# Wider value products and unrolled loops in an attention and expert kernel on one core

## The chip, the cores and the metric

The kernel runs on one core of one Trainium2 chip. The metric is the device time of a run in microseconds (us), from the first to the last instruction with what lies around it; lower is better. Engines are named as in the profile: PE (TensorE), DVE (VectorE), ACT (ScalarE), POOL (GpSimd), SP (SyncE, here the queue of DMAs).

## The reference

Input x has 64 sequences of 64 positions with 128 features, in float32; ctx is a second input of that shape. What is computed, cut to what matters:

```python
# 16 heads of 8 features; every projection is 128 x 128
def mha(xq, xkv, w, mask):
    q, k, v = (heads(a @ w_ + b_) for ...)
    scores = einsum('bhqd,bhkd->bhqk', q, k) / sqrt(8)
    out = einsum('bhqk,bhkd->bhqd', softmax(where(mask == 0, NEG, scores)), v)
    return out @ wo + bo

x = layernorm(x + mha(x, x, self_weights, causal_mask))      # attention 0
x = layernorm(x + mha(x, ctx, cross_weights, padding_mask))  # attention 1
x = layernorm(x + relu(x @ w1 + b1) @ w2 + b2)
# second block: pre-norm
n = ln1(x)
p = softmax(mean_over_positions(n) @ rw1 + rb1)              # 2 attentions, mixed per sequence
x = x + sum_m p[m] * mha_m(n, n)                             # attentions 2 and 3, no mask
n = ln2(x)
# 8 experts, the best 2 per sequence, 128 -> 256 -> 128, gelu
x = x + sum_e weight[e] * (gelu(n @ fw1[e]) @ fw2[e])
```

The kernel follows this with small differences of place (residuals and layer norms are folded into neighbouring steps). All 8 experts are computed for every sequence and weighted, with 0 for those not chosen.

## The kernel before

**Tiling.** The 64 sequences are cut into groups of 8 (512 rows). Two groups, called sets 0 and 1, are in work at a time, and a loop of 4 iterations (`NIT`) covers all eight. Every engine has its own copy of that loop (`with pe.Fori(0, NIT) as it:` on PE, L1273; likewise `sp`, `pool`, `act`, `dve`), and in it each goes through the same Python list `order`, written by `schedule()`, and emits its part of every unit. The loop runs on the chip: its body exists once in the program, `it` is a register, and the values that semaphores are waited for (`it * per_step + n`) are worked out by register instructions ahead of a wait. Behind the loop stands `end`, the experts' work of the last group of set 1.

**Attention.** There are 8 attentions for each iteration (`CORES`: set and which of the four), each with 4 pairs of sequences, so 32 pairs in an iteration and 128 in all. A pair n passes through these units, in a pipeline over three slots `psS[n % 3]` of two PSUM banks each:

- S (`S_`, L1169): PE multiplies queries and keys into 128 x 512 scores, twice for a pair (one per sequence), with a mask product after it in attentions 0 and 1 (L1172, L1175). DVE takes maxima into `rmax` (L918).
- T (L1183): PE transposes the maxima, DVE reduces them into `m` (`m2` in the code, L937), POOL spreads them into `dd` (L625).
- H (L1188): PE subtracts the maxima from the scores in PSUM; ACT takes the exponential of the pair's 128 x 1024 into `pr` (L711).
- W (`W_`, L1200): PE multiplies probabilities and values: 8 products, each with its own 128 x 128 piece of `pr` as weights and 36 columns of `vb` as the moving side (2 halves x 2 heads x 9, the ninth column being ones, so that the row sum comes with the product). In float32 each product is recorded as two matmuls and two weight loads. The outputs lie side by side in the first bank of the slot (`VB * c + 36 * t`, with `VB` = 144).
- N (`N_`, L944 and L949): DVE takes the reciprocal of the sums into `rd` and multiplies into `on`.
- O (L1212): PE transposes `on` into `psT`, ACT copies it into `o2` (`o` in the profile, L722). The slot is free when `normed` is reached.

A period of the pipeline is laid out by `period()` as: T of the pair before, N of the one before that, S's first half, O, H, S's second half, W. Between these stand side units (`place`): projections, norms (`hat`, L878), turns (L1127), feed-forward (L1233, L1239), experts (L1258 and L1264), the mixing (L1221) and the routing (L1248). All engines follow the same list; an engine waits only by semaphores.

**Around the loop's return.** The last unit of the body is an expert's second product (L1264); the first ones of the next iteration are experts' first products (L1258) on PE and statistics of the next group (L844) on DVE.

Of the kernel before, what the change touches and what calls it, by code (L numbers as in the profile page):

```python
# [12 lines left out]
P = 128  # L13
B, S, D = 64, 64, 128
H, DK = 16, 8
GB = 8
NS = 2
NIT = B // GB // NS
# [4 lines left out]
NJJ = HALF // 2  # L23
VW = DK + 1
VB = H * VW
# [5 lines left out]
ADD, SUB, MUL = ALU.add, ALU.subtract, ALU.mult  # L31
# [4 lines left out]
SPREAD = (2, 3, 4)  # L36
NP = NPAIR * len(CORES)
NSLOT = 3
OUTSIDE = (1, 2, 3)
EPS = (1e-5,) * 5 + (1e-6,) * 2  # L40
GAINS = (2, 2, 2, 0, 0, 0, 0)
# [210 lines left out]
def build(nc, x, ctx_in, mask_sa, mask_ca, w, out):  # L252
# [8 lines left out]
    with ExitStack() as stack:  # L261
# [94 lines left out]
        rd = sb("rd", [P, 2, 32])  # L356
# [111 lines left out]
        @block.sync  # L468
        def _(sp):
            nonlocal uses  # L470
            uses = step_uses

            def fetch(s, group):

                rows = bass.ts(group, T)
                sp.dma_start(xt[s][:, :, :], x_rows[rows, :].rearrange(tiles, p=P)).then_inc(x_in[s].sem, 16)
                sp.dma_start(ct[s][:, :, :], ctx_rows[rows, :].rearrange(tiles, p=P)).then_inc(ctx_ready[s].sem, 16)

            def fetch_mask(s, group):

                sp.dma_start(pm_int[:, :], pm_rows[:, bass.ts(group, T)].broadcast_to([P, T]))\
                    .then_inc(pm_in[s].sem, 16)

            sp.dma_start(m_int[:, :], mask_sa).then_inc(mask_in.sem, 16)
            fetch(0, 0)
            fetch_mask(0, 0)
            for dst, src in early:
                sp.dma_start(dst, src).then_inc(cst_in.sem, 16)  # L488
            for s in primed:
                sp.sem_inc(s, 1)  # L490
            for dst, src in late:
                sp.dma_start(dst, src).then_inc(late_in.sem, 16)

            def q(it, s, a):

                k = core_of[s, a]
                sp.wait_ge(*out_of(it, ("q", s, a)))
                sp.nop(nofuse=True)
                sp.wait_ge(*done(it, scored, 2 * NPAIR * (k - 1)))
                for j in range(HALF):  # L500
                    r = slice(2 * DK * j, 2 * DK * (j + 1))
                    c = slice(2 * P if k in SPREAD else 0, T)
                    sp.dma_start(qd[k % 2][r, j, c], qt[k % 2][r, c]).then_inc(qd_in[k % 2].sem, 16)

            def fin_(it, s, _):

                rows = bass.ts(NIT + it - 1 if s else it, T)
                sp.wait_ge(*done(it, fin_ready[s], 1))
                sp.nop(nofuse=True)
                sp.dma_start(out_rows[rows, :].rearrange(tiles, p=P), acc[s][:, :, :]).then_inc(stored[s].sem, 16)  # L510

            with sp.Fori(0, NIT) as it:
                sp.wait_ge(*done(it, x1_steps[1], 0))
                sp.nop(nofuse=True)
                fetch(1, NIT + it)
                sp.wait_ge(*done(it, pm_ready[0], 4))
                sp.nop(nofuse=True)
                fetch_mask(1, NIT + it)
                for unit, s, arg, _ in order:
                    if unit == "q":  # L520
                        q(it, s, arg)
                    if unit == "fin":
                        fin_(it, s, arg)
                    if unit == "fetch":

                        sp.wait_ge(*done(it, x1_steps[0], NT))
                        sp.nop(nofuse=True)
                        fetch(0, it + 1)
                        fetch_mask(0, it + 1)
            uses = end_uses  # L530
            for unit, s, arg, _ in end:
                if unit == "fin":
                    fin_(NIT, s, arg)
            for s in range(NS):
                sp.wait_ge(*done(NIT, stored[s], 16 * s))
# [6 lines left out]
        def _(pool):  # L542
# [6 lines left out]
            n = len(fills)  # L549
# [87 lines left out]
                pool.wait_ge(late_in.sem, N_LATE)  # L637

            mine = {"late": late_, "stats": stats_, "gain": gain, "spread": spread_, "T": T_, "fin": fin_}
            with pool.Fori(0, NIT) as it:  # L640
                for unit, s, arg, _ in order:
                    if unit in mine:
                        mine[unit](it, s, arg)
# [7 lines left out]
        def _(act):  # L651
# [105 lines left out]
            def late_(it, s, _):  # L757
# [1 line left out]

            mine = {"late": late_, "turn": turn, "q": q, "k": k_, "v": v, "H": H_, "O": O_,  # L760
                    "h": h, "mean": mean, "logits": logits, "eh": eh}
            with act.Fori(0, NIT) as it:
                for unit, s, arg, _ in order:
                    if unit in mine:
                        mine[unit](it, s, arg)
# [7 lines left out]
        def _(dve):  # L773
# [165 lines left out]

            def N_(it, _, n):  # L940

                o = psS[n % NSLOT][:, 0:2 * VB].rearrange("p (c j v) -> p c j v", j=2, v=VW)
                dve.wait_ge(*done(it, pved, n + 1))
                dve.reciprocal(rd[:, n % 2, :], o[:, :, :, DK]).then_inc(inverted.sem, 1)  # L944
                dve.wait_ge(*done(it, inverted, n + 1))
                dve.wait_ge(*done(it, o_ps, n - 1))
                for jj in range(2):
                    r = slice(64 * jj, 64 * jj + 64)
                    dve.tensor_tensor(  # L949
                        out=on[r, n % 2, :, :].rearrange("p b (c d) -> p (b c) d", d=DK), in0=o[r, :, jj, 0:DK],  # L950
                        in1=rd[r, n % 2, :].rearrange("p (c j) -> p c j", j=2)[:, :, jj].unsqueeze(2)
                        .broadcast_to([64, 16, DK]), op=MUL).then_inc(normed.sem, 1)

            def wo_(it, s, a):

# [112 lines left out]
            def late_(it, s, _):  # L1068
# [2 lines left out]
            mine = {"late": late_, "stats": stats_, "shift": shift, "norm": norm_, "spread": spread_, "q": q, "k": k_,  # L1071
                    "S": S_, "T": T_, "N": N_, "wo": wo_, "fo": fo, "mix": mix, "mean": mean, "logits": logits,
                    "probs": probs, "select": select, "init": init, "eo": eo}
            with dve.Fori(0, NIT) as it:
                for unit, s, arg, _ in order:
                    if unit in mine:
                        mine[unit](it, s, arg)
# [7 lines left out]
        def _(pe):  # L1085
# [106 lines left out]
            def W_(it, _, n):  # L1192
                k, i = divmod(n, NPAIR)
                s, a = CORES[k]
                if i == 0:
                    pe.wait_ge(*out_of(it, ("v", s, a)))
                pe.wait_ge(*done(it, exped, n + 1))
                for c in range(2):
                    for t in range(NJJ):
                        last = pe.matmul(psS[n % NSLOT][:, VB * c + 36 * t:VB * c + 36 * t + 36],  # L1200
                                         pr[:, n % 2, c, P * t:P * t + P],
                                         vb[k % 3][:, 2 * i + c, :, 2 * t:2 * t + 2, :]
                                         .rearrange("p g j v -> p g (j v)"), start=True, stop=True)
                last.then_inc(pved.sem, 1)

            def O_(it, _, n, maxima):
# [61 lines left out]
            def late_(it, s, _):  # L1268
# [1 line left out]

            mine = {"late": late_, "turn": turn, "q": q, "k": k_, "v": v, "H": H_, "W": W_, "wo": wo_, "mix": mix,
                    "h": h, "fo": fo, "logits": logits, "eh": eh, "eo": eo}
            with pe.Fori(0, NIT) as it:  # L1273
                maxima = outputs = 0
                for place, (unit, s, arg, _) in enumerate(order):
                    if unit == "S":
                        S_(it, s, arg, uses.after[place])
# [42 lines left out]
```

## Time and profile before

| what | value |
|---|---|
| runs of the kernel | 1412.74 us median of 3 (1409.7 to 1421.33) |
| the profiled execution | 1426.83 us |
| its span, first to last instruction | 1425.1 us |
| mean granted TensorE clock in it | 0.927 |
| instructions in it | 20685 |

The profile is of one execution. PE means matmuls, PEld the loads of weights, which overlap them. A line is that of the kernel before. "Granted clock" (PEclk) is the share of TensorE's full clock in a stretch: it has two levels, 1.0 (2.4 GHz) and 0.5 (1.2 GHz), and a number between them is a mean over a stretch. "Issue" is idle time for which the profile shows no cause.

### The profile page before, as it was taken

How to read it: one execution, taken by the hardware profiler on the slowest of the kernel's cores; microseconds unless marked ns; L12 is line 12 of the kernel's file. 1: busy time of each engine (PE TensorE's matmuls, PEld its weight loads, DVE VectorE, ACT ScalarE, POOL GpSimd, SP SyncE). 2: the span in 40 equal slices, each digit the busy share in tenths (PEclk: the TensorE clock that was granted, in tenths of full speed). 3: DMA queues.
4: the chain of work that ended last, by engine and by line, in shares of the span. 5: the costliest groups of instructions: out<-in, count | busy, mean ns of one | idle time of the engine just before them, and what ended most of it. 6: DMA issues, size and time to landing. Idle time of an engine off the chain costs nothing.

```text
span 1425.1 us, 20685 instructions
## 1 busy us (share of the span) xinstructions
PE 1226.4 (86%) x6063; PEld 747.0 (52%) x6063; DVE 755.9 (53%) x2400; ACT 498.5 (35%) x879; POOL 318.8 (22%) x292
## 2 busy tenths in 40 slices
PE   0898878889899897889989887888989989788998
PEld 0454455556555454555655445555555545455566
DVE  0466455554655536664456655555465554666443
ACT  0333233333333233342433323333334323334252
POOL 4123322110123313211022332211012331321100
PEclk9999998987999999896999999898799999989699
DMA  4100001000010001000010000100000000100000
GB/s 129 49 9 4 4 9 34 8 8 1 25 23 4 5 1 36 13 9 1 1 39 8 5 4 9 34 8 9 1 26 22 4 5 1 38 12 9 1 1 15
DMA packets 33896, 22.17 MB, mean 16 GB/s; under 512 B 9200, under 2 KB 29424, under 8 KB 33776
## 3 DMA queue, kind: packets, MB, share of 16 engines
q1 hardware_dynamic: 33776, 20.70, 5.5%
q8 instruction: 59, 0.97, 0.3%
q14 instruction: 61, 0.50, 0.1%
HBM read 11.51 MB, written 2.36 MB: 10 GB/s over the span
## 4 chain that ended last, share of the span: by engine, by line
PE 62%; issue 15%; DVE 13%; POOL 4%; ACT 2%; SPq 2%; DMA 1%; DVEq 0%; POOLq 0%; ACTq 0%
PE psS L1200 15%; PE psS L1169 11%; PE psS L1264 5%; PE psS L1258 5%; PE psS L1188 4%; PE psT L1212 3%; PE psG L1221 2%; PE psG L1144 2%; PE psS L1239 2%; DVE on L949 2%; DVE rd L944 2%; PE psG L1258 2%; DVE hat L878 2%; DVE m L937 2%; SPq L488 1%
## 5 line engine op out<-in xcount | busy, mean ns | idle before, releaser
L1169 PE MATMUL psS<-qd,kst 128*128 128x512 f32 x512 | 299.4, 669 | 9.8 <-ACT kst L693 6.0
L1200 PEld LDWEIGHTS psS<-vb,pr 128*128 128x128 f32 x2048 | 263.5, 205 | 53.0 <-issue 26.6
L625 POOL TENSOR_TENSOR dd<-heads_eq,m 64x512 bf16<-64x512 bf16 x128 | 132.6, 1036 | 666.5 <-DVE m L937 666.5
L1200 PE MATMUL psS<-vb,pr 128*128 128x36 f32 x2048 | 263.4, 288 | 4.0 <-ACT pr L711 4.0
L918 DVE TRANSPOSE_TENSOR_REDUCE rmax<-psS 128x16 f32<-128x512 f32 x256 | 183.3, 716 | 115.7 <-PE psS L1172 38.6
L722 ACT ACTIVATE o<-psT 64x128 f32<-64x128 f32 x256 | 68.8, 269 | 425.2 <-PE psT L1212 422.0
L937 DVE TENSOR_REDUCE m<-psT 32x32 bf16<-32x64 f32 x256 | 54.4, 212 | 204.9 <-PE psT L1183 201.0
L711 ACT ACTIVATE pr<-psS 128x1024 f32<-128x1024 f32 x128 | 131.1, 1024 | 23.2 <-PE psS L1188 21.0
L1264 PEld LDWEIGHTS psS<-e,eht 128*128 128x128 f32 x1008 | 121.3, 193 | 24.0 <-issue 20.9
L1064 DVE SCALAR_TENSOR_TENSOR acc<-psS,wsel,acc 128x128 f32<-128x128 f32 x252 | 71.0, 344 | 106.4 <-PE psS L1264 106.3
L1264 PE MATMUL psS<-e,eht 128*128 128x128 f32 x1008 | 123.6, 277 | 0.0
L1258 PE MATMUL psS<-ft,e 128*128 128x512 f32 x226 | 113.8, 619 | 6.8 <-issue 5.5
L1169 PEld LDWEIGHTS psS<-qd,kst 128*128 128x128 f32 x512 | 84.6, 206 | 53.7 <-issue 42.1
L755 ACT ACTIVATE eht<-psS 128x512 f32<-128x512 f32 x113 | 66.6, 597 | 115.8 <-PE psS L1258 115.6
L1212 PE MATMUL psT<-ident,on 128*64 128x128 f32 x256 | 53.6, 294 | 53.7 <-DVE on L949 53.5
L1188 PE MATMUL psS<-dd,spread 64*128 64x512 bf16 x256 | 85.4, 417 | 6.2 <-POOL dd L625 6.2
L1212 PEld LDWEIGHTS psT<-ident,on 128*64 128x64 f32 x256 | 19.7, 115 | 133.4 <-issue 133.4
L949 DVE TENSOR_TENSOR on<-psS,rd 64x128 f32<-64x128 f32 x256 | 73.9, 289 | 8.5
L1258 PEld LDWEIGHTS psS<-ft,e 128*128 128x128 f32 x226 | 40.0, 196 | 41.8 <-issue 41.8
L595 POOL TENSOR_TENSOR rs<-rs,mhalf_pow 128x4 f32<-128x4 f32 x32 | 32.4, 1014 | 130.2 <-DVE rs L851 130.2
L944 DVE RECIPROCAL rd<-psS 128x32 f32<-128x32 f32 x128 | 45.7, 357 | 25.0 <-PE psS L1200 21.3
L705 ACT ACTIVATE vb<-psG 64x256 f32<-64x256 f32 x128 | 48.5, 379 | 26.2 <-PE psG L1144 23.6
(170 smaller groups left out, 1361.7 us busy)
## 6 DMA issues: line engine op xcount, KB each, us to landing
qd<-qt SPq DMA_DIRECT2D x160, 32.0 KB, 2.0
xt<-in_x SPq DMA_DIRECT2D x9, 256.0 KB, 2.9
ct<-in_ctx SPq DMA_DIRECT2D x9, 256.0 KB, 3.2
pm_int<-in_mask_Bx1x1xS_if SPq DMA_DIRECT2D x9, 256.0 KB, 3.6
out<-acc SPq DMA_DIRECT2D x9, 256.0 KB, 2.3
qd<-qt SPq DMA_DIRECT2D x96, 16.0 KB, 1.8
e<-in_L_ffn_fw SPq DMA_DIRECT2D x1, 1024.0 KB, 7.0
w<-in_L_xattn_ff_w SPq DMA_DIRECT2D x2, 256.0 KB, 5.0
```

Source lines behind the costliest of these rows:

```text
L625: pool.tensor_tensor(out=dd[:, n % 2, :].rearrange("p (c q) -> p c q", q=32), in0=heads_eq[:, :].unsqueeze(2).broadcast_to([64, 16, 32]), ...
L711: act.activation(pr[:, n % 2, :, :].rearrange("p b c -> p (b c)"), psS[n % NSLOT][:, :], ACT.Exp, scale=SCALE).then_inc(exped.sem, 1)
L918: dve.tensor_reduce(rmax[:, n % 2, 16 * c:16 * c + 16], psS[n % NSLOT][:, 512 * c:512 * c + 512].rearrange("p (c k) -> p c k", k=32), axis ...
L937: dve.tensor_reduce(m2[32 * gg:32 * gg + 32, n % 2, :], src, axis=AX.X, op=ALU.max)\
L944: dve.reciprocal(rd[:, n % 2, :], o[:, :, :, DK]).then_inc(inverted.sem, 1)
L949: dve.tensor_tensor(out=on[r, n % 2, :, :].rearrange("p b (c d) -> p (b c) d", d=DK), in0=o[r, :, jj, 0:DK], in1=rd[r, n % 2, :].rearrange ...
L1169: last = pe.matmul(dst, kst[k % 2][:, b, :, :].rearrange("p g k -> p (g k)"), qd[k % 2][:, :, S * b:S * b + S], start=True, stop=a > 1)
L1188: last = pe.matmul(psS[n % NSLOT][:, 512 * c:512 * c + 512], spread[:, c, :], dd[:, n % 2, :], start=False, stop=True, skip_group_check=True)
L1200: last = pe.matmul(psS[n % NSLOT][:, VB * c + 36 * t:VB * c + 36 * t + 36], pr[:, n % 2, c, P * t:P * t + P], vb[k % 3][:, 2 * i + c, :, 2 ...
L1212: last = pe.transpose(psT[0:64, P * c:P * c + P], on[:, n % 2, c, :], ident[:, :])
L1258: pe.matmul(dst, e1[:, e, c, :], ft[s][5][:, :], start=True, stop=True).then_inc(sem_, 1)
L1264: last = pe.matmul(dst[:, P * t:P * t + P], eht[:, e % 2, c, P * t:P * t + P], e2[:, e, c, :], start=c == 0, stop=c == NC - 1)
```

## The change

Two edits. The five chip loops become Python loops, so that each of the 4 iterations stands in the program, the waits have constants, and the loop's branches and register work are gone. And each W product streams its 36 columns three times over: the moving side is read with a repeat of 3 (`broadcast_to`), which gives 108 output columns of which only the first 36 are used. The outputs need more room: they lie 128 columns apart, over both banks of the slot, and DVE reads them from there. What is computed is the same.

```diff
+NREP = 3
...
-            with sp.Fori(0, NIT) as it:
+            for it in range(NIT):
...
-            with pool.Fori(0, NIT) as it:
+            for it in range(NIT):
...
-            with act.Fori(0, NIT) as it:
+            for it in range(NIT):
...
             def N_(it, _, n):
-                o = psS[n % NSLOT][:, 0:2 * VB].rearrange("p (c j v) -> p c j v", j=2, v=VW)
+                o = psS[n % NSLOT][:, :].rearrange("p (c n) -> p c n", n=P)[:, :, 0:36]\
+                    .rearrange("p c (g j v) -> p c g j v", g=2, j=2)
                 dve.wait_ge(*done(it, pved, n + 1))
-                dve.reciprocal(rd[:, n % 2, :], o[:, :, :, DK]).then_inc(inverted.sem, 1)
+                dve.reciprocal(rd[:, n % 2, :], o[:, :, :, :, DK]).then_inc(inverted.sem, 1)
                 dve.wait_ge(*done(it, inverted, n + 1))
                 dve.wait_ge(*done(it, o_ps, n - 1))
                 for jj in range(2):
                     r = slice(64 * jj, 64 * jj + 64)
                     dve.tensor_tensor(
-                        out=on[r, n % 2, :, :].rearrange("p b (c d) -> p (b c) d", d=DK), in0=o[r, :, jj, 0:DK],
-                        in1=rd[r, n % 2, :].rearrange("p (c j) -> p c j", j=2)[:, :, jj].unsqueeze(2)
-                        .broadcast_to([64, 16, DK]), op=MUL).then_inc(normed.sem, 1)
+                        out=on[r, n % 2, :, :].rearrange("p b (c g d) -> p (b c) g d", g=2, d=DK),
+                        in0=o[r, :, :, jj, 0:DK],
+                        in1=rd[r, n % 2, :].rearrange("p (c g j) -> p c g j", g=2, j=2)[:, :, :, jj].unsqueeze(3)
+                        .broadcast_to([64, 2 * NJJ, 2, DK]), op=MUL).then_inc(normed.sem, 1)
...
-            with dve.Fori(0, NIT) as it:
+            for it in range(NIT):
...
                 for c in range(2):
                     for t in range(NJJ):
-                        last = pe.matmul(psS[n % NSLOT][:, VB * c + 36 * t:VB * c + 36 * t + 36],
+                        last = pe.matmul(psS[n % NSLOT][:, 512 * c + P * t:512 * c + P * t + 36 * NREP],
                                          pr[:, n % 2, c, P * t:P * t + P],
                                          vb[k % 3][:, 2 * i + c, :, 2 * t:2 * t + 2, :]
-                                         .rearrange("p g j v -> p g (j v)"), start=True, stop=True)
+                                         .rearrange("p g j v -> p g (j v)").unsqueeze(1)
+                                         .broadcast_to([P, NREP, 2, 2 * VW]), start=True, stop=True)
                 last.then_inc(pved.sem, 1)
...
-            with pe.Fori(0, NIT) as it:
-                maxima = outputs = 0
+            for it in range(NIT):
+                maxima = outputs = pairs[0] = 0
```

The order of the work is left as it was. On PE, the end of the loop's body and what follows it in the program, before (L1264 and L1258 are the experts' products):

```order
497 L1110 REGISTER_ALU
498 L1112 REGISTER_ALU x2
499 L1264 MATMUL psS<-e,eht 128x128 x8
500 L1273 REGISTER_ALU
501 L1273 COMPARE_AND_BRANCH
```

And PE in the changed kernel, where the first iteration passes into the second (L1268 is the line that was L1264, L1262 that which was L1258):

```order
320 L1262 MATMUL psS<-ft_0,e 128x512 x2
321 L1268 MATMUL psS<-e,eht 128x128 x16
322 L1262 MATMUL psS<-ft_1,e 128x512
323 L1262 MATMUL psG<-ft_1,e 128x512
324 L1262 MATMUL psS<-ft_1,e 128x512 x2
```

The register steps and the branch are gone, and the next iteration's products follow directly. On PE again, a period of the attention, before:

```order
213 L1169 MATMUL psS<-qd,kst 128x512
214 L1175 MATMUL psS<-ones_row,pm_bias 128x512
215 L1200 MATMUL psS<-vb,pr 128x36 x8
216 L1180 REGISTER_ALU
217 L1183 MATMUL psT<-ident,rmax 32x128
218 L1169 MATMUL psS<-qd,kst 128x512
219 L1175 MATMUL psS<-ones_row,pm_bias 128x512
220 L1212 MATMUL psT<-ident,on 64x128 x2
221 L1186 REGISTER_ALU
222 L1188 MATMUL psS<-dd,spread 128x512 x2
```

and in the changed kernel (L1203 is the line that was L1200):

```order
150 L1172 MATMUL psS<-qd,kst 128x512
151 L1178 MATMUL psS<-ones_row,pm_bias 128x512
152 L1203 MATMUL psS<-vb,pr 128x108 x8
153 L1186 MATMUL psT<-ident,rmax 32x128
154 L1172 MATMUL psS<-qd,kst 128x512
155 L1178 MATMUL psS<-ones_row,pm_bias 128x512
156 L1216 MATMUL psT<-ident,on 64x128 x2
157 L1191 MATMUL psS<-dd,spread 128x512 x2
```

The matmuls stand in the same order; W has 108 columns for 36, and the register steps ahead of the waits are missing.

## Rows read from the trace of the kernel before

**Rows 1.** The page, part 1: busy time, share of the span, instructions.
```profile
PE 1226.4 (86%) x6063; PEld 747.0 (52%) x6063; DVE 755.9 (53%) x2400; ACT 498.5 (35%) x879; POOL 318.8 (22%) x292
```

**Rows 2.** The page, part 4: the chain that ended last, by engine.
```profile
PE 62%; issue 15%; DVE 13%; POOL 4%; ACT 2%; SPq 2%; DMA 1%; DVEq 0%; POOLq 0%; ACTq 0%
```

**Rows 3.** The page, part 5: groups of line 1200; busy, mean ns, idle before.
```profile
L1200 PEld LDWEIGHTS psS<-vb,pr 128*128 128x128 f32 x2048 | 263.5, 205 | 53.0 <-issue 26.6
...
L1200 PE MATMUL psS<-vb,pr 128*128 128x36 f32 x2048 | 263.4, 288 | 4.0 <-ACT pr L711 4.0
```

**Rows 4.** Busy time by stretch, all engines: length, busy and count each, PEclk, DMA.
```profile
141.00:147.00 6.00, 5.35 (x17) 2.44 (x16) 2.55 (x6) 2.58 (x5) 2.53 (x2) 0.72 0.00 0
213.00:222.00 9.00, 7.02 (x24) 4.55 (x25) 2.88 (x6) 2.61 (x4) 2.94 (x1) 0.62 0.02 5
244.00:256.00 12.00, 11.24 (x32) 5.66 (x32) 8.27 (x31) 2.81 (x6) 3.08 (x3) 0.57 0.00 0
312.00:341.00 29.00, 28.63 (x91) 16.48 (x90) 13.41 (x40) 6.62 (x12) 3.11 (x3) 0.53 0.00 1
387.00:396.00 9.00, 7.51 (x21) 4.03 (x22) 5.09 (x8) 1.79 (x3) 3.24 (x2) 0.62 0.19 44
...
1326.00:1355.00 29.00, 28.63 (x90) 16.48 (x89) 13.42 (x40) 6.80 (x12) 3.11 (x3) 0.53 0.00 1
```

**Rows 5.** Timeline of PE before 215: start, us, what, idle before.
```profile
214.11 1.11 PE L1127 MATMUL psS<-ident,hat 128*128 128x128 f32 x4 [4.33 <-DVE hat L878]
```

**Rows 6.** Busy time by stretch, all engines, ahead of 313.
```profile
304.00:313.00 9.00, 7.37 (x47) 4.95 (x46) 4.37 (x10) 2.91 (x6) 1.03 (x1) 1.00 0.00 0
```

**Rows 7.** The same stretch, line 1200 alone: PE, PEld, PEclk, DMA.
```profile
304.00:313.00 9.00, 3.85 (x32) 3.73 (x32) 1.00 0.00 0
```

**Rows 8.** Timeline of PE, line 1200, one place in two iterations.
```profile
136.96 1.98 PE L1200 MATMUL psS<-vb,pr 128*128 128x36 f32 x16
...
146.57 1.87 PE L1200 MATMUL psS<-vb,pr 128*128 128x36 f32 x16
...
476.41 1.98 PE L1200 MATMUL psS<-vb,pr 128*128 128x36 f32 x16
...
484.42 1.87 PE L1200 MATMUL psS<-vb,pr 128*128 128x36 f32 x16
```

**Rows 9.** Timeline of PE from 304 to 341, of the low piece at 313.
```profile
304.26 1.87 PE L1200 MATMUL psS<-vb,pr 128*128 128x36 f32 x16
...
310.71 1.98 PE L1200 MATMUL psS<-vb,pr 128*128 128x36 f32 x16 [0.82 <-ACT pr L711]
...
315.96 1.87 PE L1248 MATMUL psG<-rw,nbc 128*128 128x8 f32 x8
...
335.10 2.07 PE L1221 MATMUL psG<-wo,o 128*128 128x128 f32 x8
...
338.67 1.88 PE L1258 MATMUL psG<-ft,e 128*128 128x512 f32 x2
340.38 1.88 PE L1200 MATMUL psS<-vb,pr 128*128 128x36 f32 x16
```

**Rows 10.** The chain in order of time, 300 to 500: start, us, what.
```profile
340.55 1.71 PE psS L1200 x16
...
364.75 1.72 PE psS L1258 x4
366.46 1.78 PE psS L1264 x16
```

**Rows 11.** Timeline of PE at 438, behind W, T and S.
```profile
438.19 0.38 PE L1212 MATMUL psT<-ident,on 128*64 128x128 f32 x2 [0.49 <-DVE on L949]
```

**Rows 12.** Waits of PE and of DVE: us in total, times, longest.
```profile
PE psS L1258 <- issue: 5.5, 3, 1.9
...
DVE st L844 <- issue: 6.1, 3, 2.1
```

## The prediction

> **What bounds the kernel now.** I read the busy table first: PE is busy for 86% of the span and no other engine for more than 53% [rows 1]. The chain of waits agrees: 62% of it stands on PE, 13% on DVE [rows 2]. In the costliest groups the products of probabilities and values (line 1200, "W" below) stand near the top, with 263.4 us as matmuls and 263.5 us as weight loads [rows 3]. Eight W products, recorded as 16 matmuls, belong to each of the 32 x 4 = 128 pairs.
>
> Then the granted clock, stretch by stretch [rows 4]. A mean of 0.53 over 29 us means that 2 x 0.47 x 29 = 27.3 us of it ran at 1.2 GHz and the rest at 2.4. So read, one iteration of the loop has four such pieces: 6.8 us (213 to 222), 10.3 us (244 to 256), 27.3 us (312 to 341) and 6.8 us (387 to 396), and the other iterations repeat them at the same places (1326 to 1355 is the last one's copy of the third). The first iteration has 3.4 us more (141 to 147). The first and the fourth piece come after PE had nothing to do, as at 214.11, where it had waited 4.33 us for hat [rows 5]. The second and third lie in the attention part, where PE hardly waits: in the 9 us before the clock falls at 313 PE is busy for 7.37 us [rows 6], but 3.85 us of that are W matmuls, 32 records of 36 columns [rows 7]. It is the same before the fall at 244. These two pieces and the 3.4 us make 4 x 37.6 + 3.4 = 154 us at 1.2 GHz, among W products of 36 columns. The third piece ends when mixing, a 512-column product and experts' work stand between the W's.
>
> **What the clock costs there.** Best seen where one place of the program is met at both clocks. In the first iteration W starts at 136.96 and 146.57, 9.61 us apart, with 3.4 us of it at 1.2 GHz; the same place in the second is 476.41 to 484.42, 8.01 us at 2.4 GHz all through [rows 8]. So 3.4 us low cost 1.60 us, 0.47 for each. For the third piece: W starts at 310.71 and three pairs later at 340.38, 29.67 us [rows 9]. A pair at full clock beside it takes 310.71 - 304.26 = 6.45 us. The three pairs hold besides L1248 (1.87 us), L1221 (2.07) and L1258 (1.88), which at full clock take half, 2.9 us. Then 3 x 6.45 + 2.9 = 22.3 us, and the piece costs 7.4 us, 0.27 for each low us. The factor is less than 0.5 since, at full clock, PE waits for DVE and ACT instead (0.82 us before the W at 310.71 alone).
>
> **The change part by part.** Its order of instructions is that of before; only register work and branches are gone.
>
> 1. *Columns.* W streams 108 columns where it streamed 36. If the fall at 244 and 313 comes from how little PE streams there, both go away with the tripling: in the W's themselves the streaming goes from about a quarter of the time to near the whole of it (a 512-column record takes 1.72/4 = 0.43 us [rows 10], so 36 columns take 0.03 us and 108 take 0.09, in the 0.107 us that one of 16 records has). Gain in each iteration: 27.3 + 10.3 low us at 0.27, 10.2 us; four times, 41, and 1.6 of the first iteration: 43 us. Bounds: 0 if the clock takes no notice, 154 x 0.47 = 72 us if all of it is paid at the dearer rate. I take 43, since 0.27 is read in the largest of the pieces. The pieces after an idle wait hold no W and stay; while PE is idle there, the clock matters to nobody.
>
> 2. *Price of the columns.* A weight load ahead of each W hides the stream or doesn't. The trace has a near twin: the experts' second product (L1264), with the same weight size and 128 columns, takes 1.78 us for 16 records in the chain, against 1.71 us for the 16 of W [rows 10]. So 92 more columns cost 0.07 us for the group, which is the last stream standing alone, and 72 more cost 0.055. After W comes a wait chain (maxima, reciprocal, normalising, then L1212, before which PE idles 0.49 us [rows 11]), so that a later end of W moves on undiminished: 128 x 0.055 = 7 us. Bounds: 0, and 2048 x 72 x 0.43/512 = 124 us if nothing of the streams is hidden. I take 7, the nearest row.
>
> 3. *DVE's reading.* The reciprocal reads the same 32 elements and the products the same 64 x 128, at another stride and from both banks of the slot. The trace shows no such stride. As DVE waits elsewhere and these take 45.7 + 73.9 us in all by their groups, a tenth more would be 12 us, of which the attention chain would show most; a tenth less likewise. I take 0, as the counts are equal. The whole slot was already kept until `normed`, so no bank becomes free later.
>
> 4. *Loops.* At each of the 3 returns PE starts line 1258 after an unexplained wait, 5.5 us in all, and DVE its statistics, 6.1 us [rows 12]. PE's goes, and DVE, whose hat holds up PE next, starts earlier by as much: 5.5 us. Three table loads of ACT at the loop's head go too; they end before the weights' PE is ready, so nothing. The register steps before the waits are gone as well, but an engine does them while its earlier work runs: behind W, the DVE operations follow each other without a gap that such a step would explain. I take 0 for them and bound them by 3 us. The program that is fetched is as long as what the loop executed, so I add no fetch cost; bounds for the item 0 and 9 us.
>
> Sum, on the profiled execution's 1426.8 us: -43 + 7 - 5.5 = -41.5, so 1385 us. The median of the runs is 1412.7, 14 us lower, which would make it 1371. If the runs without a profile are quicker because their clock fell less often, there is less to regain and the first figure holds; if by a fixed amount, the second does. I take 1376 us.
>
> **The rivals.**
>
> A. *The clock takes no notice of columns.* Then only items 2 and 4 are left: 1412.7 + 7 - 5.5 = 1414 us. For it: at 244 and 313 PE counts as busy by its records, so that a rule of busy time alone would see no difference between 36 and 108 columns. The Trainium skill (TensorE: Matmul & The Clock Gate, Part 1: The HAM clock gate) says that the gate goes by how busy PE has been lately, and it warns of idle gaps between bursts of matmuls; taken at its word it speaks against this change, which fills no gap, and for the 1414 us. Against A: the falls at 213 and 387 obey such a rule, those at 244 and 313 don't, with PE 7.37 of 9 us busy before [rows 6] and no wait over 0.82 us.
>
> B. *The streams aren't hidden.* Then W costs up to 124 us more, at every one of 2048 records: with the clock's gain 1412.7 - 43 - 5.5 + 124 = 1488 us, without it 1531. It turns slower than before from 48.5/124, that is if two fifths of the added stream stand beside nothing. For it: the trace shows no 108-column stream, nor one whose source is read three times over. Against it: L1264 at 128 columns [rows 10].
>
> C. *The clock's low pieces move.* The falls follow where the work stands in time; with other lengths some may appear at idle places that escaped before, or a part of the attention falls stays. With half of the 43 us kept, 1376 + 21 = 1397 us.
>
> **How the numbers follow.** Forecast (1376, its own range 1358 to 1392): 0.65. C: 0.15. A: 0.14. B: 0.06. The range 1352 to 1415 leaves B out and a gain near the upper bound, and takes in A. A change of 1% (14 us) is about the least that a measurement of this kernel tells from none. Faster by more than that: the forecast and nearly all of C, 0.79. Within 1%: A, 0.14. Slower: B, 0.07.
>
> **What would show it.** Right: the clock at 2.4 GHz through the attention part (mean near 0.98 instead of 0.927), pieces at 1.2 GHz left only behind idle waits; pairs without other work at 6.0 to 6.5 us; 16 W records in about 1.77 us; no "issue" wait at line 1258. The forecast is wrong if low pieces still stand between W's (A, C), or if a W group takes over 2 us at full clock (B), or if DVE's reciprocal grows past 400 ns.

## The result and the profile after

The changed kernel takes 1374.82 us (median of 4 runs, 1373.26 to 1380.64), against 1415.63 for the kernel before in the runs beside it (1409.7 to 1421.33). The ratio is 0.972, with a 95% interval from 0.9667 to 0.9772. The forecast was 1376. Runs more than 1.5% above the quickest of their kernel count as slow and stay out of the ratios.

| | before | after |
|---|---|---|
| median of the runs | 1415.63 us | 1374.82 us |
| the profiled execution, its span | 1426.83, 1425.1 us | 1373.26, 1371.1 us |
| mean granted clock in it | 0.927 | 0.978 |
| instructions | 20685 | 18537 |

The page, part 1, of the changed kernel answers to [rows 1], and part 4 to [rows 2]:

```profile
PE 1164.9 (85%) x6063; PEld 716.8 (52%) x6063; DVE 752.2 (55%) x2400; ACT 495.2 (36%) x876; POOL 317.8 (23%) x292
...
PE 58%; DVE 19%; issue 12%; POOL 4%; ACT 3%; SPq 2%; DMA 1%; POOLq 0%; DVEq 0%; ACTq 0%
```

PE did the same 6063 records in 61.5 us less busy time, though 2048 of them have three times the columns. On the chain, PE and "issue" lost share, and DVE, whose work is the same, gained it.

The costliest groups, of the changed kernel: line, engine, operation, tiles, count, then busy us and mean ns, then idle time before and what ended it. The first two answer to [rows 3]:

```profile
L1203 PEld LDWEIGHTS psS<-vb,pr 128*128 128x128 f32 x2048 | 244.5, 193 | 48.3 <-ACT pr L712 25.9
L1203 PE MATMUL psS<-vb,pr 128*128 128x108 f32 x2048 | 254.8, 277 | 4.6 <-ACT pr L712 3.3
...
L951 DVE TENSOR_TENSOR on<-psS,rd 64x128 f32<-64x128 f32 x256 | 73.9, 289 | 8.5
...
L946 DVE RECIPROCAL rd<-psS 128x32 f32<-128x32 f32 x128 | 45.8, 357 | 25.5 <-PE psS L1203 21.7
```

W's group is 8.6 us smaller with 108 columns than it was with 36. DVE reads the new layout in the time that it needed for the old one.

Busy time by stretch, of the changed kernel, over the four places of [rows 4] in the first iteration (213 is taken with 210), with the stretch from 304 as in [rows 6]. The columns are those of [rows 4]; PEclk is the third number from the end:

```profile
141.00:147.00 6.00, 5.19 (x28) 3.34 (x28) 3.62 (x8) 2.65 (x4) 4.11 (x3) 1.00 0.01 3
236.00:256.00 20.00, 16.50 (x83) 9.16 (x83) 15.81 (x61) 6.15 (x11) 5.85 (x6) 1.00 0.01 1
304.00:313.00 9.00, 7.37 (x39) 4.48 (x38) 3.93 (x12) 3.30 (x8) 1.04 (x1) 0.94 0.00 0
...
312.00:341.00 29.00, 24.97 (x126) 15.65 (x124) 13.94 (x44) 12.44 (x21) 3.11 (x3) 0.94 0.00 1
387.00:396.00 9.00, 9.00 (x44) 4.97 (x43) 4.25 (x16) 5.01 (x8) 2.05 (x2) 1.00 0.00 1
1326.00:1355.00 29.00, 29.00 (x169) 21.27 (x168) 13.06 (x48) 12.82 (x21) 1.27 (x1) 1.00 0.04 10
210.00:222.00 12.00, 9.04 (x42) 6.78 (x42) 2.94 (x6) 4.71 (x6) 3.64 (x2) 0.72 0.04 11
```

Read column by column: from 236 to 256 the clock is at 1.0, where before it fell for 10.3 us. The 27.3 us from 312 have become 2 x 0.06 x 29 = 3.4 us. The piece at 213, behind PE's wait for hat, stands as it was: 2 x 0.28 x 12 = 6.7 us. A further piece of 3.4 us is at 496, and the place of 312 has one again in the third iteration, here in the stretch around 960:

```profile
956.00:968.00 12.00, 10.37 (x50) 6.43 (x49) 5.95 (x20) 2.54 (x7) 2.07 (x2) 0.86 0.00 0
```

Over the whole execution 1.2 GHz was granted for 2 x 0.073 x 1425 = 208 us before and 2 x 0.022 x 1371 = 60 us after, by the mean clocks.

The timeline of PE, of the changed kernel, for the pairs of [rows 9] (start, us, what, idle before):

```profile
305.61 2.04 PE L1203 MATMUL psS<-vb,pr 128*128 128x108 f32 x16 [0.82 <-ACT pr L712]
310.27 1.06 PE L1252 MATMUL psG<-rw,nbc 128*128 128x8 f32 x8
312.33 3.37 PE L1203 MATMUL psS<-vb,pr 128*128 128x108 f32 x16
319.56 2.04 PE L1203 MATMUL psS<-vb,pr 128*128 128x108 f32 x16
324.22 1.16 PE L1225 MATMUL psG<-wo,o 128*128 128x128 f32 x8
327.30 1.12 PE L1262 MATMUL psG<-ft,e 128*128 128x512 f32 x2 [1.06 <-DVE acc L981]
328.27 1.93 PE L1203 MATMUL psS<-vb,pr 128*128 128x108 f32 x16
```

From the W behind [0.82] to the third one after it are 22.66 us, where it was 29.67: 7.0 us less, with 3.4 us of it still low (the W at 312.33, 3.37 us long). In the second iteration, with no low piece there, the same distance is 21.0 us (W at 631.32 and 652.34). The mixing (L1225, which was L1221) takes 1.16 us where it took 2.07. What waits now is PE, for DVE and ACT: 1.06 us at 327.30.

The return of the loop, PE and DVE of the changed kernel, where [rows 12] has its issue waits:

```profile
365.55 1.02 PE L1262 MATMUL psS<-ft,e 128*128 128x512 f32 x2
366.41 1.02 PE L1262 MATMUL psG<-ft,e 128*128 128x512 f32 x2
367.27 1.88 PE L1262 MATMUL psS<-ft,e 128*128 128x512 f32 x4
...
373.27 1.03 PE L1130 MATMUL psS<-ident,hat 128*128 128x128 f32 x4 [2.33 <-DVE hat L879]
```

PE goes on at once. The wait for hat behind it remains.

### The profile page after: what moved, and what is told of

Its sections match the earlier page's. It is cut to its first block, busy times and chain, and to the rows that moved or that the text cites. A ratio compares the mean times of both kernels' runs of the same rounds, so it can differ in the third digit from the quotient of the medians.

```text
span 1371.1 us, 18537 instructions
## 1 busy us (share of the span) xinstructions
PE 1164.9 (85%) x6063; PEld 716.8 (52%) x6063; DVE 752.2 (55%) x2400; ACT 495.2 (36%) x876; POOL 317.8 (23%) x292
## 4 chain that ended last, share of the span: by engine, by line
PE 58%; DVE 19%; issue 12%; POOL 4%; ACT 3%; SPq 2%; DMA 1%; POOLq 0%; DVEq 0%; ACTq 0%
PE psS L1203 15%; PE psS L1172 8%; PE psS L1268 6%; PE psS L1262 5%; DVE on L951 4%; DVE rd L946 3%; PE psS L1191 3%; PE psG L1147 2%; PE psS L1243 2%; PE psT L1216 2%; DVE hat L879 2%; PE psG L1225 2%; PE psG L1262 2%; DVE m L938 2%; POOL resid L608 1%
## 5 line engine op out<-in xcount | busy, mean ns | idle before, releaser
L1172 PE MATMUL psS<-qd,kst 128*128 128x512 f32 x512 | 272.7, 614 | 11.2 <-ACT kst L694 6.5
L1203 PEld LDWEIGHTS psS<-vb,pr 128*128 128x128 f32 x2048 | 244.5, 193 | 48.3 <-ACT pr L712 25.9
L1203 PE MATMUL psS<-vb,pr 128*128 128x108 f32 x2048 | 254.8, 277 | 4.6 <-ACT pr L712 3.3
L1268 PEld LDWEIGHTS psS<-e,eht 128*128 128x128 f32 x1008 | 120.8, 192 | 22.5 <-issue 22.5
L1268 PE MATMUL psS<-e,eht 128*128 128x128 f32 x1008 | 122.5, 276 | 0.1
L1262 PE MATMUL psS<-ft,e 128*128 128x512 f32 x226 | 111.7, 609 | 0.8 <-issue 0.8
L1172 PEld LDWEIGHTS psS<-qd,kst 128*128 128x128 f32 x512 | 78.1, 190 | 50.2 <-issue 44.5
L1216 PE MATMUL psT<-ident,on 128*64 128x128 f32 x256 | 49.0, 273 | 65.0 <-DVE on L951 64.8
L1191 PE MATMUL psS<-dd,spread 64*128 64x512 bf16 x256 | 77.1, 381 | 5.6 <-POOL dd L626 5.6
L951 DVE TENSOR_TENSOR on<-psS,rd 64x128 f32<-64x128 f32 x256 | 73.9, 289 | 8.5
L946 DVE RECIPROCAL rd<-psS 128x32 f32<-128x32 f32 x128 | 45.8, 357 | 25.5 <-PE psS L1203 21.7
L1262 PEld LDWEIGHTS psS<-ft,e 128*128 128x128 f32 x226 | 39.7, 194 | 34.7 <-issue 34.7
```

Source lines behind the costliest of these rows:

```text
L946: dve.reciprocal(rd[:, n % 2, :], o[:, :, :, :, DK]).then_inc(inverted.sem, 1)
L951: dve.tensor_tensor(out=on[r, n % 2, :, :].rearrange("p b (c g d) -> p (b c) g d", g=2, d=DK), in0=o[r, :, :, jj, 0:DK], in1=rd[r, n % 2, ...
L1172: last = pe.matmul(dst, kst[k % 2][:, b, :, :].rearrange("p g k -> p (g k)"), qd[k % 2][:, :, S * b:S * b + S], start=True, stop=a > 1)
L1191: last = pe.matmul(psS[n % NSLOT][:, 512 * c:512 * c + 512], spread[:, c, :], dd[:, n % 2, :], start=False, stop=True, skip_group_check=True)
L1203: last = pe.matmul(psS[n % NSLOT][:, 512 * c + P * t:512 * c + P * t + 36 * NREP], pr[:, n % 2, c, P * t:P * t + P], vb[k % 3][:, 2 * i + ...
L1216: last = pe.transpose(psT[0:64, P * c:P * c + P], on[:, n % 2, c, :], ident[:, :])
```

## The experiments

"After" and "before" mean the two kernels of the change. Each of the ten was timed beside runs of before; e1 to e4 beside a median of 1418.56 us, e5, e6, e8 and e9 beside 1419.82, e7 and e10 beside 1417.88.

**e1_unrolled_36.** The written-out loops with 36 columns. The outputs still lie 128 columns apart over both banks, as in after.

```diff
-NREP = 3
+NREP = 1
```

> The changed kernel with 36 columns in each value product; unrolled, outputs laid over both banks as in the changed kernel. Theory (the 36 columns let the clock fall in the attention part): the pieces at 1.2 GHz between value products come back, some 30 to 40 us in each iteration, and the time is 1374.8 + 43 - 7 = 1411 us, mean granted clock near 0.93. Rival (the gain is the unrolling's, by removed register work and by work standing elsewhere in time): the clock stays near 0.98 and the time falls to 1374.8 - 7 = 1368 us.

Measured: 1388.16 us (1378.73 to 1393.3, 4 runs), ratio 0.9766 (0.9708 to 0.9823). The mean clock of its runs is 0.951 to 0.967, where before has 0.930 to 0.946 beside it. Neither theory: unrolling (with the wider layout of the outputs) takes 30 us, not 5.5, and does it partly by the clock. The layout doesn't do it: e6 below has it too, with loops, and keeps most of its falls. Busy time by stretch in this kernel, first at the early places, then at the copies of the third piece in iterations 3 and 4:

```profile
236.00:256.00 20.00, 17.29 (x100) 10.65 (x98) 15.43 (x57) 6.97 (x14) 5.12 (x5) 1.00 0.02 5
...
312.00:341.00 29.00, 25.63 (x137) 15.47 (x137) 15.37 (x49) 12.60 (x20) 3.54 (x4) 0.97 0.00 1
...
956.00:990.00 34.00, 31.54 (x116) 18.98 (x117) 16.01 (x45) 8.87 (x16) 3.80 (x4) 0.65 0.00 0
1290.00:1322.00 32.00, 30.81 (x108) 18.62 (x108) 14.13 (x41) 7.58 (x13) 3.11 (x3) 0.57 0.00 1
```

With 36 columns the same piece of program escapes the fall in one iteration and has 2 x 0.35 x 34 = 24 us of it in another. Before, every iteration had it [rows 4].

**e2_loops_108.** The wider products alone, the five chip loops kept. Of the edit, the product itself:

```diff
-                        last = pe.matmul(psS[n % NSLOT][:, VB * c + 36 * t:VB * c + 36 * t + 36],
+                        last = pe.matmul(psS[n % NSLOT][:, 512 * c + P * t:512 * c + P * t + 36 * NREP],
```

> The changed kernel with the five chip loops kept; 108 columns. Theory: the clock's gain is there without unrolling, and only the three returns of the loop are added: 1374.8 + 5.5 = 1380 us, clock near 0.975. Rival (the gain is the unrolling's): 1415.6 + 7 = 1423 us, clock near 0.93.

Measured: 1385.66 us (1378.17 to 1387.92, 4 runs), ratio 0.9753 (0.97 to 0.9806), clock 0.973 to 0.979. The theory's side, 5 us above its number. Busy time by stretch in this kernel, at the two places and in the 9 us ahead of the pair at which the clock fell in before (its W starts at 307.67 here, at 310.71 there):

```profile
244.00:256.00 12.00, 10.47 (x56) 6.17 (x56) 8.95 (x32) 3.91 (x7) 3.08 (x3) 1.00 0.00 0
312.00:341.00 29.00, 25.39 (x137) 15.60 (x135) 14.59 (x47) 13.29 (x22) 3.10 (x3) 1.00 0.01 2
...
301.00:310.00 9.00, 7.37 (x46) 4.96 (x45) 4.27 (x10) 2.86 (x5) 1.03 (x1) 1.00 0.00 0
```

At 1.00 in both. Ahead of the place PE is busy for 7.37 of 9 us, exactly as before the fall in [rows 6], and here the clock stays up: with the loops kept and PE as busy by its records, the columns keep the clock. The loops cost 1385.66 - 1374.82 = 10.8 us by the medians, 8.5 by the means, with some 6.6 either way from the scatter of the four runs of each; I had 5.5. The timeline of this kernel at its first return, PE, ACT and DVE, shows more than the issue wait:

```profile
368.61 1.12 PE L1262 MATMUL psS<-ft,e 128*128 128x512 f32 x2 [2.15 <-issue]
...
369.83 1.28 ACT L756 ACT_TABLE_LOAD   x1 [6.31 <-PE psS L1262]
369.91 0.87 DVE L845 BATCH_NORM_STATS2 st<-xt 128x6 f32<-128x128 f32 x4 [2.19 <-issue]
...
376.56 0.66 PE L1130 MATMUL psS<-ident,hat 128*128 128x128 f32 x4 [2.24 <-DVE hat L879]
```

From the experts' first product to the hat's turn are 376.56 - 368.61 = 7.95 us, much as in after (373.27 - 365.55 = 7.72). So the stall goes through to hat in full. From the last W before a return to the first after it, this kernel takes 62.09, 63.52 and 61.67 us, and after 59.11, 59.11 and 57.92: 11.1 us in these two executions, of which PE's own issue waits are 6.0. But the low pieces behind the returns aren't the same in the two: 3.4, 6.8 and 3.4 us here, 6.8, 6.8 and none in after. Before and e1 have 6.8 us low behind each of their returns. Timeline of PE, the last W before the first return and the first one after it, of before:

```profile
348.57 1.89 PE L1200 MATMUL psS<-vb,pr 128*128 128x36 f32 x16
...
410.54 1.87 PE L1200 MATMUL psS<-vb,pr 128*128 128x36 f32 x16
```

These are 61.97 us, and e1 has 59.10 (338.24 to 397.34). The other two returns give 61.97 and 62.00 against 58.95 and 59.16. At an equal clock the three returns cost 8.7 us, 2.9 each.

Between the returns something is left too. Timeline of DVE and PE at the second pair of attention 4, first of this kernel:

```profile
241.47 0.62 DVE L849 BATCH_NORM_AGGREGATE mv<-st 128x2 f32<-128x6 f32 x4
242.13 0.17 DVE L852 TENSOR_SCALAR rs<-mv 128x4 f32<-128x4 f32 x1
242.29 0.72 DVE L919 TRANSPOSE_TENSOR_REDUCE rmax<-psS 128x16 f32<-128x512 f32 x1
...
243.07 0.28 PE L1186 MATMUL psT<-ident,rmax 128*32 128x128 f32 x1 [0.53 <-DVE rmax L919]
```

and of after:

```profile
239.84 0.38 DVE L849 BATCH_NORM_AGGREGATE mv<-st 128x2 f32<-128x6 f32 x4
240.25 0.17 DVE L852 TENSOR_SCALAR rs<-mv 128x4 f32<-128x4 f32 x1
240.33 0.72 DVE L919 TRANSPOSE_TENSOR_REDUCE rmax<-psS 128x16 f32<-128x512 f32 x1
...
241.10 0.28 PE L1186 MATMUL psT<-ident,rmax 128*32 128x128 f32 x1 [0.20 <-DVE rmax L919]
```

The same four aggregates take 0.62 us with the loop and 0.38 without, and PE waits 0.53 for 0.20. Summed over the pairs of an iteration that both kernels run at full clock, the difference is 0.56 us, 2.2 in all, and 0.33 of the 0.56 stands at this one pair.

It is tempting to put this down to the register steps, but the traces speak against that. Every pair has such steps ahead of its waits, and in the fourth iteration 21 of the 30 distances from W to W agree within 0.02 us between the two kernels. Of the 14 groups of aggregates in an iteration 12 take 0.38 us with the loops too. And a group is held up once in after as well, which has no register steps. Timeline of DVE, of after:

```profile
1168.85 0.25 DVE L849 BATCH_NORM_AGGREGATE mv<-st 128x2 f32<-128x6 f32 x2
1169.27 0.25 DVE L849 BATCH_NORM_AGGREGATE mv<-st 128x2 f32<-128x6 f32 x2 [0.16 <-issue]
```

So at most pairs the register steps cost nothing, as I had it. What holds up two groups in each iteration of the loop isn't shown.

**e3_unrolled_72.** Two passes for three.

```diff
-NREP = 3
+NREP = 2
```

> The changed kernel with two repeats, 72 columns, in place of three. Theory: the tail of each pair is half as long (0.03 us less for 128 pairs, 3.5 us less), and the clock lies between: if two repeats already hold it, 1371 us; if about half of the falls are back, 1374.8 + 21 - 3.5 = 1393 us. Rival (the clock takes no notice of columns): 1374.8 - 3.5 = 1371 us with a clock as in the 36-column kernel.

Measured: 1377.92 us (1372.43 to 1379.83, 4 runs), ratio 0.972 (0.9674 to 0.9767), clock 0.969 to 0.977. Not to be told from after. 72 columns hold the clock nearly as well; the group of 16 W records takes 1.90 us at full clock, for 1.87 with 36 columns and 1.93 with 108.

**e4_last_36.** Only the last of a pair's eight products keeps 36 columns, so the stream that nothing hides is short again.

```diff
+                        r = 1 if (c, t) == (1, NJJ - 1) else NREP
-                        last = pe.matmul(psS[n % NSLOT][:, 512 * c + P * t:512 * c + P * t + 36 * NREP],
+                        last = pe.matmul(psS[n % NSLOT][:, 512 * c + P * t:512 * c + P * t + 36 * r],
```

> The changed kernel, with the eighth and last value product of each pair at 36 columns and the seven others at 108. Theory of the price (only the last stream stands alone, the others are hidden behind the next weight load): each pair ends 0.06 us earlier, 1374.8 - 7 = 1368 us at the same clock. Rival (the price is spread over all eight streams): a seventh or eighth of it, under 1 us, so 1374 us.

Measured: 1366.74 us (1365.51 to 1372.42, 4 runs), ratio 0.965 (0.9601 to 0.97), clock 0.977 to 0.979. That is 8.1 us below after at the same clock (8.0 by the means, with 5.5 either way), so 0.063 us for each of 128 pairs, where I had 0.055 from the experts' product. The traces agree without that scatter: at full clock the group of a pair is 1.87 us again, as in before, for 1.93 in after, and the first pair of attention 2 takes 5.98 us in before and here, 6.04 in after. So the price of the columns is the last stream of a pair; the other seven are hidden.

**e5_loops_108_late** and **e6_loops_108_early.** Loops kept; 108 columns only in attentions 4 to 7, or only in 0 to 3.

```diff
+                        r = NREP if k >= 4 else 1
```

> Chip loops kept; 108 columns in attentions 4 to 7 alone, 36 in attentions 0 to 3. Theory (the columns act where the long low pieces stood, which is attentions 4 and 7): the clock's gain is all there and half of the 128 tails are saved, 1385.7 - 3.5 = 1382 us, low time as with 108 columns everywhere (61 us). Rival (the gain comes from elsewhere, say from the two banks' layout or the whole time's shift): near the kernel before, 1418 us.

Measured: 1387.69 us (1382.27 to 1388.86, 4 runs), ratio 0.9771 (0.9727 to 0.9815), clock 0.969 to 0.975.

```diff
+                        r = NREP if k < 4 else 1
```

> Chip loops kept; 108 columns in attentions 0 to 3 alone, 36 in attentions 4 to 7. Theory: the pieces of 10 and 27 us at 1.2 GHz stay, and half of the tails are paid for nothing, 1418.6 + 3.5 = 1422 us; if the shift of time breaks the repetition of the pieces, down to 1400. Rival (any use of 108 columns gains in proportion): 1402 us.

Measured: 1412.10 us (1399.86 to 1433.6, 10 runs), ratio 0.9944 (0.9904 to 0.9984), clock 0.928 to 0.951. Busy time by stretch, of the kernel with 36 columns late, at the third piece's copies:

```profile
642.00:672.00 30.00, 29.27 (x94) 17.12 (x93) 12.98 (x39) 7.29 (x13) 2.85 (x3) 0.56 0.00 1
980.00:1008.00 28.00, 27.25 (x93) 16.60 (x93) 12.25 (x36) 6.80 (x12) 2.52 (x3) 0.59 0.00 1
```

and of the kernel with 36 columns early, in attention 2 of iterations 2 and 3, where before had no fall:

```profile
478.00:494.00 16.00, 15.51 (x58) 8.37 (x57) 6.79 (x23) 2.75 (x6) 2.49 (x3) 0.68 0.00 1
806.00:822.00 16.00, 15.50 (x56) 7.96 (x55) 6.83 (x22) 3.13 (x6) 2.92 (x3) 0.69 0.00 1
```

The long falls stand where 36 columns are left, and only there. Widening attentions 4 to 7 alone takes 32.1 us of the 32.9 of e2; attentions 0 to 3 alone take 7.7. That the late falls came back in e6 after 108 columns in the first half suggests that what counts is the work near them. Both kernels have the outputs over both banks, so the layout isn't what holds the clock. The new pieces at 478 and 806, of 10.2 us each, are rival C in small: with 36 columns a place that escaped before can fall once its surroundings shift.

**e7_last_36_filled.** The version of e4, with 512-column products in the idle time before three of the waits for hat. Their results are read by nobody: the transposes behind them overwrite the bank.

```diff
+FILL = {(0, 4): 4, (0, 0): 2, (1, 3): 1}
...
+                for _ in range(FILL.get((s, i), 0)):
+                    pe.matmul(dst, ident[:, :], e1[:, 0:2, :, :].rearrange("p e c f -> p (e c f)"),
+                              start=True, stop=True)
```

> The kernel with the last value product of a pair at 36 columns (1366.7 us), and besides products of the identity and 512 columns of expert weights, whose results nobody reads, where PE waits for hat: four before the turn of set 0's second norm (idle 4.4 us there), two at the head of an iteration (2.3 us), one before the turn of set 1's third norm (1.7 us). Theory (what is left at 1.2 GHz follows an idle PE): these pieces, some 14 us in each iteration, go; the products are hidden in the wait; each piece costs 1 to 2 us, so 1366.7 - 10 = 1357 us with a clock of 0.99. Rival (PE's speed after these waits is hidden by DVE and ACT anyway, or the products end late): no gain, 1367 us, or some us more.

Measured: 1363.27 us (1361.67 to 1365.73, 6 runs), ratio 0.9606 (0.9561 to 0.9651), clock 0.988 to 0.992. Timeline of PE in this kernel at the place of [rows 5]:

```profile
214.95 3.60 PE L1127 MATMUL psS<-e,ident 128*128 128x512 f32 x8
219.49 0.66 PE L1134 MATMUL psS<-ident,hat 128*128 128x128 f32 x4 [0.95 <-DVE hat L880]
```

The idle time is filled and the turn runs at full clock (0.66 us, 1.11 before). Yet the mean clock of 0.990 for e4's 0.978 is 2 x 0.012 x 1365 = 33 us less at 1.2 GHz, and the time is only 3.5 us less by the medians (4.5 by the means): some 0.1 us for each. The rival was nearer. It fits that behind such a wait other engines set the pace, though no run takes that apart. It is the fastest of the kernels tried, faster than both kernels of the change.

**e8_loops_36_plus_1** and **e9_loops_36_plus_2.** By now I had a theory for e1: before repeats itself from one iteration to the next (338 to 339 us from first W to first W), the falls come again at the same places, and unrolling breaks the repetition. So these shift every iteration of before by a little work on DVE at the loop's head (0.86 us in e8, by its trace).

```diff
+        idle = sb("idle", [P, 960])
             with dve.Fori(0, NIT) as it:
+                dve.memset(idle[:, :], 0.0)
```

> The kernel before, with a memset of a scratch tile of 960 float32 at the head of DVE's loop: 1.0 us more work on the path of each iteration and nothing else. Theory (the same low pieces come back in all four iterations because an iteration's length, 337.9 us, brings it to the same place against the clock's own steps each time; unrolling gained more than its removed work by breaking that): the long pieces leave at least one iteration of four, 8 us each, and in spite of 4 us more work the time falls to about 1400 us. Rival (36 columns cost the same wherever the iteration stands, and the unrolling's 30 us are removed work): 1418.6 + 4 = 1423 us, the same pieces in every iteration.

Measured: 1422.76 us (1414.05 to 1427.44, 10 runs), ratio 1.0019 (0.9989 to 1.0049). In e9 the tile is `[P, 2112]` in bf16. I meant that for 2.0 us, but its trace has 0.94 us for each memset, so that e9 is much the same experiment as e8.

> The kernel before with a memset of 2112 bfloat16 at the head of DVE's loop: 2.0 us more for each iteration. Theory: as with 1 us, the pieces no longer stand in every iteration, about 1404 us, less low time than the 209 us of before. Rival: 1418.6 + 8 = 1427 us.

Measured: 1425.52 us (1407.24 to 1431.22, 10 runs), ratio 0.9999 (0.9955 to 1.0044). The iterations no longer repeat (337.3, 334.4 and 339.0 us in e8, 335.7, 330.0 and 336.2 in e9) and the falls move, but nothing is gained: clock 0.933 in both profiled executions, where the runs of before beside them have 0.929 to 0.949. So broken repetition by itself doesn't give e1's gain, at least with shifts of this size.

**e10_unrolled_36_late.** A second attempt at e1: the loop's version gives PE a longer gap behind DVE (the 0.53 for 0.20 us above), and perhaps gaps of tenths decide at 36 columns. So e1 gets 0.27 us on DVE at that place.

```diff
+                if (s, k) == (1, 4):
+                    dve.memset(idle[:, :], 0.0)
```

> The unrolled 36-column kernel (1388.2 us, mean clock 0.951 to 0.967) with one memset of 256 float32, 0.27 us, on DVE behind the means of set 1's norm 4: it brings back there the 0.24 us by which register steps made DVE late in the loops' version, and with it PE's longer wait before the transposed maxima of the second pair of attention 4. Theory (unrolling at 36 columns gains over its removed work since PE idles less at such places, and so the clock falls less often): the 10-us low piece at that place is there in most iterations, the clock goes to about 0.945 and the time to 1388 + 1 + 2 x 3 = 1395 us. Rival (that place doesn't matter for it): 1389 us, the clock as in the unrolled 36-column kernel.

Measured: 1393.25 us (1380.64 to 1408.42, 6 runs), ratio 0.9814 (0.9745 to 0.9882), clock 0.941 to 0.965. Four of its runs lie at 1380.64 to 1399.82 and have the mean of e1's four (1387.1 us both); the other two, 1401.73 and 1408.42, are what lifts the median. Busy time by stretch of this kernel, at the two places in the first iteration, then at attention 4 in the other three:

```profile
236.00:256.00 20.00, 18.80 (x77) 10.82 (x78) 13.63 (x52) 5.46 (x10) 4.08 (x4) 0.74 0.00 1
312.00:341.00 29.00, 28.15 (x95) 16.74 (x93) 12.85 (x40) 7.39 (x13) 2.92 (x3) 0.61 0.00 1
566.00:586.00 20.00, 17.20 (x99) 10.56 (x98) 15.43 (x58) 6.98 (x14) 5.12 (x5) 1.00 0.02 5
890.00:910.00 20.00, 16.64 (x82) 9.03 (x81) 15.90 (x61) 6.15 (x11) 5.97 (x6) 1.00 0.00 1
1216.00:1236.00 20.00, 19.14 (x72) 10.49 (x71) 11.62 (x45) 4.45 (x8) 4.09 (x4) 0.66 0.00 0
```

At attention 4, where the memset stands, the clock falls in the first iteration and the fourth and holds in the second and third; e1, without the memset, has that fall in its third iteration alone. In the first iteration the third piece is back too (0.61, 0.97 in e1), but in this execution the clock is low for less time in all than in e1's (mean 0.964 against 0.951). That doesn't settle it, so inconclusive.

## Why the prediction was right, and where it was not

The two edits by themselves and together, in medians:

| | 36 columns | 108 columns |
|---|---|---|
| chip loops | 1418.56 (before, in the runs beside e1 and e2) | 1385.66 (e2) |
| written out | 1388.16 (e1) | 1374.82 (after) |

- **Item 1, the clock's gain, 43 us: right.** With the loops kept the columns take 32.9 us net; with the 8.1 us that they cost (e4) the gain is 41.0. By the ends of W, the four pairs of the third piece went from 37.78 us to 29.11 in an iteration of after that has no fall there, 8.7 us where I had 7.4, and attention 4's two from 15.97 to 12.23, 3.7 where I had 2.8. That is 4 x 12.4 + 1.5 = 51 us on the profiled execution. It had a low clock, 0.927, where the runs beside e1 have 0.930 to 0.946, so the median had fewer low us to regain. The two differences, a factor of 0.27 that was too small and a profile with more low time than usual, run against each other, so that the closeness of 41 and 43 is in part luck. The factor was too small because I took every pair without other work at 6.45 us at full clock: three pairs with their side work came to 22.3 us, and they take 21.0.
- **Item 2, the columns' price, 7 us: right,** and for the reason given, the near twin's row. It measured 8.1.
- **Item 3, DVE's reading, 0: right.** 45.8 and 73.9 us for 45.7 and 73.9.
- **Item 4, the loops, 5.5 us: the step that was mis-sized.** I counted PE's issue wait at the return and said that DVE "starts earlier by as much". At 108 columns unrolling is worth 10.8 us by the medians; that is past my bound of 9, but by the means it may be anything from 2 to 15. The traces place it better: the three returns cost 8.7 us at an equal clock, 2.9 each for my 1.8, and 2.2 us more stand between the returns, over half of it behind one group of aggregates that takes 0.62 for 0.38 us. The 0 for the register steps held: most pairs take the same time with them as without. What delays the group, and what the rest of a return's 2.9 us is, stays open.
- **What no item held** is that the two edits share a gain. At 36 columns unrolling is worth 30.4 us, with a better clock too (the mean of e1's runs is 0.959, for 0.937 of before's beside it, 2 x 0.022 x 1400 = 62 us less at 1.2 GHz). The columns are then worth only 13.3 us more. Had unrolling been the whole change, I would have been 25 us off. My sum came out right since I priced the clock wholly in item 1, and with 108 columns nothing is left for unrolling to save there. By medians the three parts are -41.0, +8.1 and -10.8, together -43.7 for my -41.5.
- **The choice of 1376** between 1371 (the sum from the median) and 1385 (from the profiled execution): the second missed by 10 us, the first by 4. I had no row to choose by, so that 1376 came within 1.2 us is luck. The profiled execution was a long one with a low clock, so it had more of just the thing that the change removes.
- **The rivals.** A, that columns don't matter, fell with e2, where the clock holds at both places though PE is as busy ahead of them as before (7.37 of 9 us). The Trainium skill (TensorE: Matmul & The Clock Gate, Part 1: The HAM clock gate) lets the gate go by how busy PE has been; if that is read as the busy time of the profile's records, e2 should have kept the falls. It didn't, and the measurement decides: the records' busy time doesn't tell whether the clock holds, and the number of columns behind each weight load makes a difference. B, streams that aren't hidden, fell with e4: 8.1 us is 7% of 124. C showed in small, and with it the sign I had named for a wrong forecast, low pieces between W's: 3.4 us each at 312, 496 and 960. In before the piece at 312 alone was 27.3 us in every iteration.
- **What was to be seen** was: mean clock 0.978 (I had "near 0.98"), W at 1.77 us in the chain of waits; pairs without other work at 5.8 to 6.5 us; reciprocal at 357 ns; issue wait at that line 0.8 us in all, for 5.5. The chain's row of after, in order of time (start, us, what), answers to [rows 10]:

```profile
328.43 1.77 PE psS L1203 x16
```

What stays open is why unrolling at 36 columns has fewer falls. e8 and e9 speak against repetition; e10 says nothing either way about small gaps behind DVE. Nor is it shown which of the two, the returns or the register steps, it is that matters there. A kernel with the loops' branches but constants for the waits would part the two, and it was not tried.

## What to carry to other kernels

Where the granted clock falls in a stretch in which PE hardly waits, look at what its matmuls stream: here, behind 128-column float32 weight loads, two or three times the 36 columns cost nothing but the last stream of a group and kept the clock up for nearly all of the time; leave that last one short. Price a chip loop by the distance of the same work across its return, at an equal clock, and not by the issue wait alone. Before a difference in one group is put down to a cause that stands everywhere, look whether the other places show it. When two edits act on one cause, such as the clock, run each alone before giving either its gain.

## What the runs showed of the hardware that was not expected

- Time at 1.2 GHz has no single price. In the attention 10.3 us cost 3.7, 0.36 each; behind idle waits e7 gave 3.5 us for 33, 0.1 each.
- With equal busy time ahead (7.37 of 9 us) the clock fell behind W's of 36 columns and held behind W's of 108. It isn't held for certain: after still has 3.4 us low at the same place in two iterations of four.
- With 36 columns left in a part of the attention one and the same program gets another clock in each run: nine runs of e6 have 0.935 to 0.951 and times over 20 us (1399.86 to 1420.26), e7's six, with the clock held, over 4.
- The loop's return stalls PE and DVE alike, by 2.15 and 2.19 us without a releaser in the profile, and puts a table load of 1.28 us on ACT each time.
